# Full attention: the low parts of the probabilities computed by column halves on two engines, in place of alternate whole steps

## The chip, the cores and the metric

The kernel runs on one NeuronCore of one Trainium2 chip. The metric is the device time of one execution in microseconds (us), as the median of several runs.

## The reference

A small language-model tower over x of shape (4, 1024) tokens, width 128, is computed in float32: two layers of windowed attention with a feed-forward block, then a full attention, a top-2-of-8 mixture of experts, a causal grouped attention with rotary embedding, and a top-2-of-16 mixture. The change lies in the full attention alone. Its core, where the kernel treats all 1024 tokens of a batch as one sequence, is:

```
def _L0_attn_ref(input_x, gamma, beta, w_xyz, b_xyz, w_end, b_end):
    ...
    xyz = (xn @ w_xyz + b_xyz).reshape(b, l, 3, h, ch).transpose(2, 0, 3, 1, 4)
    q, k, v = (xyz[0], xyz[1], xyz[2])
    scores = jnp.einsum('bhqc,bhkc->bhqk', q * scale, k)
    attn = jax.nn.softmax(scores, axis=-1)
    z = jnp.einsum('bhqk,bhkc->bhqc', attn, v).transpose(0, 2, 1, 3).reshape(b, l, c)
    z = z @ w_end + b_end
    return input_x + z
```

There are 4 batches and 8 heads of 16 channels.

## The kernel before

The program is a chain of phases; at each `phase_end` all five engines meet. Inside a phase the engines run their own instruction streams, which are written out by hand and tied by counting semaphores. The full attention is one phase, `attn_*` called with the geometry whose mode is "full".

Its work is cut in **units**, one for each batch and head, 32 in all. Four of them stand in the body of a loop (`walk`, slots 0 to 3), and the last four follow the loop. Each unit has 8 **steps** t, one for each block of 128 keys, against all 1024 queries. The work of one step of unit u:

- TensorE, `attn_pe`: two score matmuls with queries on the partitions (L1078), of 512 keys each, for the row maxima of the unit after next; two score matmuls with keys on the partitions (L1114), for step t+3; two products of the values with the high parts (L1142), one for each half of 512 queries; and two with the low parts (L1148). Order in a step: maximum matmul, the two L1114, maximum matmul, the two L1142, the two L1148. Ahead of step 0 it transposes the maxima of the next unit (`turn_max`, L1089).
- VectorE, `attn_dve`: two reductions of 128x512 from PSUM (L1253) for the row maxima, and then, in `rest_of` with `make_rest`, the low part of step t+2 if that step is VectorE's. At a unit's end follow a last reduction (L1260) and, at the next unit's step 0, a negation (L1270). The maxima run through two PSUM banks: matmul number s waits until reduction s-2 has been done.
- ScalarE, `attn_act`: the exponential of 128x1024 scores of step t+3 (L1206), and at a unit's end the copy of the result out of PSUM (L1223).
- GpSimd, `attn_pool`: the low part of step t if that step is GpSimd's; after step 1 the three-way split of the next unit's maxima (`split`, L1034 to L1037, four instructions that wait for one another); after step 5 the value tables of the unit after next (`values`, L1012 to L1017, six instructions).
- SyncE's DMA queue: loads of the next four units' operands, the split maxima to their rows, and the results to memory.

The probability p is a float32 of 32 bits. Its upper 16 bits, read in place, are a bfloat16, the high part (`R["high"]`); the low part `R["rest"]` is p minus the high part, kept as fp32r. All of p, high and rest are rings of four tiles, so a subtraction of step m waits for the exponential of m and for the value products of step m-4. Which engine subtracts is the string `REST_FULL = "vpvpvpvp"`: VectorE (v) the even steps, GpSimd (p) the odd ones, each 128x1024. `rest_no` turns a step into the count to wait for on `rest_v` or `rest_p`. The causal attention has the same code with its own string and with 1024 - 128 t columns in step t.

## Time and profile before

| | us |
|---|---|
| median of 3 runs | 2949.19 (2946.23 to 2951.24) |
| the profiled execution | 2943.78 |
| its span, first to last instruction | 2942.1 |
| outside the span | 1.7 |
| TensorE busy | 2148.7 |
| VectorE busy | 1930.1 |
| GpSimd busy | 1247.7 |
| ScalarE busy | 1137.5 |

Busy times are the sums of an engine's instructions in the profiled execution; matmuls are pipelined and their ends are modelled, so the shares tell less than the starts of the instructions, which are what the timeline gives. The full attention runs from about 1009 us to about 1551 us of the span; the causal attention, from about 2077 us to 2483 us, has the same two kinds of subtraction in other widths. The timeline merges like neighbours: "x2" stands for two instructions, with the time from the first one's start to the second one's end. "L908" is the subtraction on either engine.

### The profile page before, as it was taken

To read this page: it belongs to the slowest core of one execution; us is meant where nothing else is said; L and a number is where in the kernel's file an instruction comes from. 1 tells how busy PE (TensorE), PEld (TensorE's weight loads), DVE (VectorE), ACT (ScalarE), POOL (GpSimd) and SP (SyncE) were. 2 spreads that over 40 slices of the span, in tenths; PEclk is the share of its full clock that TensorE was granted. 3 is DMA by queue.
4 is the path that set the end of the run, shared out by engine and by line. 5 is a ranking of instruction groups with operands and counts; after the bars stand their busy time and mean duration, and the time that the engine had idled before them with its cause. 6 is when DMAs were issued, how large, how long until landed. Compare 5 with 4: busy or idle time off the path is not lost.

```text
span 2942.1 us, 46938 instructions
## 1 busy us (share of the span) xinstructions
PE 2148.7 (73%) x11683; PEld 1240.1 (42%) x11683; DVE 1930.1 (66%) x3880; ACT 1137.5 (39%) x1904; POOL 1247.7 (42%) x1378
## 2 busy tenths in 40 slices
PE   2559957489787799999995269553899996346763
PEld 1347724367544233333331269531344442336662
DVE  3844454645536688888886424367899996786662
ACT  1324533244533155555553034321344444124441
POOL 5310020300202288888885563434455554553134
PEclk9879978799888699999996589766899999566565
DMA  3554310744303511121114233224122223312232
GB/s 84 207 140 114 80 59 12 272 113 115 99 0 127 182 40 40 40 49 40 40 38 139 81 99 98 64 85 171 35 59 55 54 59 77 101 49 83 80 90 72
DMA packets 225859, 253.31 MB, mean 86 GB/s; under 512 B 33255, under 2 KB 159240, under 8 KB 225228
## 3 DMA queue, kind: packets, MB, share of 16 engines
q1 hardware_dynamic: 216492, 232.68, 27.2%
q0 software_dynamic: 9216, 18.89, 2.4%
q8 instruction: 62, 1.02, 0.2%
q14 instruction: 89, 0.72, 0.1%
HBM read 128.31 MB, written 122.32 MB: 85 GB/s over the span
## 4 chain that ended last, share of the span: by engine, by line
PE 39%; DVE 18%; issue 12%; SPq 9%; POOL 8%; DMA 6%; ACT 3%; DVEq 1%; POOLq 1%; ACTq 1%; PEldq 0%
PE bank L1148 6%; PE bank L1078 6%; PE bank L1142 5%; PE bank L1114 4%; SPq L937 4%; PE bank L1842 3%; DVE work L1253 2%; DMA work<-rows_scr 2%; DVE work L459 2%; POOL rows_scr L1700 2%; PE bank L1441 2%; POOL work L651 2%; PE bank L1448 2%; POOL work L1709 2%; DVE work L434 2%
## 5 line engine op out<-in xcount | busy, mean ns | idle before, releaser
L1206 ACT ACTIVATE work<-bank 128x1024 f32<-128x1024 f32 (+2 forms) x704 | 522.1, 742 | 661.3 <-PE bank L1114 343.5
L1253 DVE TENSOR_REDUCE work<-bank 128x1 f32<-128x512 f32 (+1 forms) x896 | 529.9, 626 | 80.1 <-PE bank L1078 58.8
L908 POOL TENSOR_TENSOR r_work<-work 128x1024 fp32r<-128x1024 f32 (+4 forms) x256 | 425.0, 1660 | 239.4 <-ACT work L1206 239.0
L1078 PE MATMUL bank<-work 96*128 96x512 bf16 (+1 forms) x896 | 334.8, 377 | 57.8 <-DMA work<-v_scr 46.6
L908 DVE TENSOR_TENSOR r_work<-work 128x1024 fp32r<-128x1024 f32 (+3 forms) x256 | 296.4, 1158 | 21.2 <-ACT work L1206 19.8
L1142 PE MATMUL bank<-work 128*64 128x512 bf16 (+1 forms) x896 | 276.8, 378 | 27.7 <-ACT work L1219 22.7
L1148 PE MATMUL bank<-r_work,vr_all 128*64 128x512 f32 (+1 forms) x896 | 296.9, 401 | 0.0
L1114 PE MATMUL bank<-work 99*128 99x512 bf16 (+1 forms) x896 | 269.2, 362 | 0.5 <-ACT work L1206 0.5
L1709 POOL DMA_INDIRECT work<-made_scr,work x128 | 126.5, 988 | 279.7 <-DMA made_scr<-work 193.5
L1250 DVE TENSOR_REDUCE work<-bank 96x4 f32<-96x512 f32 x192 | 131.7, 687 | 154.9 <-PE bank L1073 149.1
L651 POOL TENSOR_TENSOR work<-work 128x352 bf16<-128x352 f32 (+2 forms) x80 | 90.6, 1132 | 266.3 <-DVE work L778 266.3
L1078 PEld LDWEIGHTS bank<-work 96*128 96x128 bf16 x896 | 87.2, 97 | 243.2 <-DVE work L1253 136.9
L1001 POOL COPY work<-work 128x192 f32<-128x192 f32 x64 | 22.2, 347 | 357.9 <-PE bank L1134 330.8
L1134 PE MATMUL bank<-work 128*64 128x96 f32 x1536 | 170.3, 255 | 0.0
L1148 PEld LDWEIGHTS bank<-r_work,vr_all 128*64 128x64 f32 x896 | 90.6, 134 | 174.6 <-issue 160.9
L1700 POOL DMA_INDIRECT rows_scr<-work x128 | 128.3, 1002 | 75.1 <-issue 38.4
L1142 PEld LDWEIGHTS bank<-work 128*64 128x64 bf16 x896 | 66.5, 108 | 193.1 <-issue 148.5
L1741 PE MATMUL bank<-ident,work 128*128 128x128 f32 x216 | 57.5, 359 | 115.3 <-DMA work<-rows_scr 113.5
L1134 PEld LDWEIGHTS bank<-work 128*64 128x64 f32 x1536 | 134.1, 138 | 15.1
L1217 ACT ACTIVATE work<-bank 64x384 f32<-64x384 f32 x192 | 92.8, 483 | 79.9 <-PE bank L1134 79.9
L1069 PE MATMUL bank<-band_q,identb 96*96 96x512 bf16 x192 | 82.7, 431 | 52.6 <-DMA work<-v_scr 52.0
L1114 PEld LDWEIGHTS bank<-work 99*128 99x128 bf16 x896 | 88.2, 100 | 47.6 <-issue 6.1
(258 smaller groups left out, 4400.2 us busy)
## 6 DMA issues: line engine op xcount, KB each, us to landing
z_scr<-work SPq DMA_DIRECT2D x384, 64.0 KB, 1.9
work<-z_scr SPq DMA_DIRECT2D x96, 256.0 KB, 4.0
work<-k_stack SPq DMA_DIRECT2D x64, 222.0 KB
work<-q_stack SPq DMA_DIRECT2D x64, 216.0 KB
work<-rows_scr SPq DMA_DIRECT2D x108, 128.0 KB, 2.3
made_scr<-work SPq DMA_DIRECT2D x108, 128.0 KB, 1.8
work<-q_stack SPq DMA_DIRECT2D x64, 192.0 KB
work<-k_stack SPq DMA_DIRECT2D x64, 192.0 KB
```

Of the source, the lines that this page charges most:

```text
L651: pool.tensor_tensor(parts[:, 2, c0:c0 + w], R["f"][:, n % 3, 0:w], parts[:, 1, c0:c0 + w], ALU.subtract).then_inc(S["q"], 1)
L908: eng.tensor_tensor(R["rest"][t % 4][:, lo:T], R["p"][t % 4][:, lo:T], R["high"][t % 4][:, lo:T], ALU.subtract).then_inc(S[name], 1)
L1078: last = pe.matmul(o[:, 0:w], R["q"][0:sr, j, t * P:(t + 1) * P], R["k"][0:sr, j, k0:k0 + w], start=True, stop=True)
L1114: last = pe.matmul(o[:, c0 - half * CH:CH], R["k"][0:er, j, t * P:(t + 1) * P], R["q"][0:er, j, c0:c1], start=True, stop=True)
L1134: last = pe.matmul(bank[0:Z_ROWS, 5 + t, x * g["qt"]:(x + 1) * g["qt"]], R["vf"][:, j % 4, 4 * t + x, :], R["p"][t][:, x * g["qt"]:(x + 1) ...
L1142: pe.matmul(bank[0:Z_ROWS, 6 + half, c0 - half * CH:CH], R["vb"][:, j % 4, t, :], R["high"][t % 4][:, c0:c1], start=(t == 0), stop=(g["mod ...
L1148: last = pe.matmul(bank[0:Z_ROWS, 6 + half, c0 - half * CH:CH], R["vr"][:, j % 4, t, :], R["rest"][t % 4][:, c0:c1], start=False, stop=(g[ ...
L1206: act.activation(o, x, ACT.Exp, scale=SCALE).then_inc(S["exp"], 1)
L1250: ins = v.tensor_reduce(R["m"][0:g["qt"], j % 4, t:t + 4], o[0:g["qt"], :].rearrange("p (t k) -> p t k", t=4), AX_X, ALU.max)
L1253: ins = v.tensor_reduce(R["mh"][:, j % 4, t, k0 // CH:k0 // CH + 1], o[:, 0:w], AX_X, ALU.max)
L1700: pool.indirect_dma_start(out=rows_scr[h], out_offset=row_index(k, t), in_=ln_n[:, t, :], in_offset=None).then_inc(SX[f"placed{h}"], 16)
L1709: pool.indirect_dma_start(out=got_rows[:, r, k, :], out_offset=None, in_=made_scr[h][0:total // HALVES * SLOTS_IN_TILE, :], in_offset=row_ ...
```

## The change

In the full attention each of the 8 steps of a unit is subtracted by both engines: VectorE takes columns 0 to 511, GpSimd columns 512 to 1023. The semaphores `rest_v` and `rest_p` are each raised 8 times in a unit in place of 4. TensorE waits for `rest_v` ahead of the first L1148 matmul and for `rest_p` ahead of the second, in place of one wait ahead of both. Where in the streams the subtractions stand is unchanged: VectorE that of step t+2 after step t's reductions, GpSimd that of step t at step t. The causal attention keeps its string.

```diff
--- before.py
+++ after.py
@@ -57,7 +57,7 @@
 CREDIT = 4
 SLOTS = 4
 
-REST_FULL = "vpvpvpvp"
+REST_FULL = "bbbbbbbb"
 REST_CAUSAL = "vpvpvpvp"
 BIG = 3.0e38
 TWO_ONES = float(np.array([0x3F803F80], np.uint32).view(np.float32)[0])
@@ -115,7 +115,7 @@
         before["oev"] += calls * U * g["evacs"]
         before["z"] += calls * (U // 2) * len(g["z_parts"])
         for who in "vpn":
-            before["rest_" + who] += calls * U * g["rest"].count(who)
+            before["rest_" + who] += calls * U * rests_by(g, who, len(g["rest"]))
         before["mx"] += calls * U * len(max_steps(g))
         before["red"] += calls * U * (len(max_steps(g)) + 1)
         before["sc"] += calls * U * g["steps"]
@@ -129,6 +129,11 @@
 def tiles_in_half(experts):
 
     return (TOP * N // HALVES + experts * (SLOTS_IN_TILE - 1)) // SLOTS_IN_TILE
+
+
+def rests_by(g, who, steps):
+
+    return sum(x == who or (x == "b" and who in "vp") for x in g["rest"][0:steps])
 
 
 def max_steps(g):
@@ -876,11 +881,10 @@
 
             return g["before"]["sc"] + (l * U + g["slots"] * i + j) * g["steps"] + t
 
-        def rest_no(g, l, i, j, t):
-
-            who = g["rest"][t]
-            n = g["before"]["rest_" + who] + (l * U + g["slots"] * i + j) * g["rest"].count(who)
-            return n + g["rest"][0:t + 1].count(who), "rest_" + who
+        def rest_no(g, l, i, j, t, who):
+
+            n = g["before"]["rest_" + who] + (l * U + g["slots"] * i + j) * rests_by(g, who, len(g["rest"]))
+            return n + rests_by(g, who, t + 1)
 
         def following(i, j, t, ahead, steps, slots):
 
@@ -897,16 +901,17 @@
             for j in range(n):
                 body(U // n - 1, j, j < n - 2, j < n - 1)
 
-        def make_rest(eng, S, l, g, i, j, t):
+        def make_rest(eng, S, l, g, i, j, t, who):
 
             R = AB[g["mode"]]
-            n, name = rest_no(g, l, i, j, t)
-            lo = t * P if g["mode"] == "causal" else 0
+            lo, hi = t * P if g["mode"] == "causal" else 0, T
+            if g["rest"][t] == "b":
+                lo, hi = (0, CH) if who == "v" else (CH, T)
             m = step_no(g, l, i, j, t)
             eng.wait_ge(S["exp"], at(m + 1))
             eng.wait_ge(S["pv"], at(m + 1 - 4))
-            eng.tensor_tensor(R["rest"][t % 4][:, lo:T], R["p"][t % 4][:, lo:T], R["high"][t % 4][:, lo:T],
-                              ALU.subtract).then_inc(S[name], 1)
+            eng.tensor_tensor(R["rest"][t % 4][:, lo:hi], R["p"][t % 4][:, lo:hi], R["high"][t % 4][:, lo:hi],
+                              ALU.subtract).then_inc(S["rest_" + who], 1)
 
         def attn_sp(sp, S, l, g):
             R = AB[g["mode"]]
@@ -1038,8 +1043,8 @@
 
             def body(i, j, ahead, more):
                 for t in range(g["steps"]):
-                    if g["rest"][t] == "p":
-                        make_rest(pool, S, l, g, i, j, t)
+                    if g["rest"][t] in "pb":
+                        make_rest(pool, S, l, g, i, j, t, "p")
                     if more and t == 1 and g["late"]:
                         split(i + (j + 1) // g["slots"], (j + 1) % g["slots"])
                     if ahead and t == (0 if g["mode"] == "window" else 5):
@@ -1142,9 +1147,9 @@
                     pe.matmul(bank[0:Z_ROWS, 6 + half, c0 - half * CH:CH], R["vb"][:, j % 4, t, :],
                               R["high"][t % 4][:, c0:c1], start=(t == 0), stop=(g["mode"] == "causal"),
                               skip_group_check=True)
-                n, name = rest_no(g, l, i, j, t)
-                pe.wait_ge(S[name], at(n))
                 for half, c0, c1 in halves:
+                    who = "vp"[half] if g["rest"][t] == "b" else g["rest"][t]
+                    pe.wait_ge(S["rest_" + who], at(rest_no(g, l, i, j, t, who)))
                     last = pe.matmul(bank[0:Z_ROWS, 6 + half, c0 - half * CH:CH], R["vr"][:, j % 4, t, :],
                                      R["rest"][t % 4][:, c0:c1], start=False,
                                      stop=(g["mode"] == "causal" or t == g["steps"] - 1), skip_group_check=True)
@@ -1282,8 +1287,8 @@
                 v.sem_inc(S["split"], 1)
 
             def rest_of(i, j, t):
-                if g["rest"][t] == "v":
-                    make_rest(v, S, l, g, i, j, t)
+                if g["rest"][t] in "vb":
+                    make_rest(v, S, l, g, i, j, t, "v")
 
             def body(i, j, ahead, more):
                 i2, j2 = i + (j + 2) // g["slots"], (j + 2) % g["slots"]
```

## Rows read from the trace of the kernel before

**Rows 1.** The page's own line and its part 1, whole kernel.

```profile
span 2942.1 us, 46938 instructions
...
PE 2148.7 (73%) x11683; PEld 1240.1 (42%) x11683; DVE 1930.1 (66%) x3880; ACT 1137.5 (39%) x1904; POOL 1247.7 (42%) x1378
```

**Rows 2.** Busy time by stretch: full attention, 1300 to 1370 us (columns as its line names them).

```profile
core 0: us, PE busy (x) PEld busy (x) DVE busy (x) ACT busy (x) POOL busy (x), PEclk, DMA share, GB/s
1300.00:1370.00 70.00, 69.27 (x269) 21.68 (x268) 62.64 (x91) 37.97 (x38) 56.98 (x60) 1.00 0.19 43
```

**Rows 3.** Chain that ended last: start us, us, what; first and last of 28 alike.

```profile
1041.25 0.86 DVE r_work L908
...
1500.72 0.85 DVE r_work L908
```

**Rows 4.** Timeline, TensorE, one step: start us, us, engine line op, out<-in, count [idle<-releaser].

```profile
1302.52 0.64 PE L1142 MATMUL bank<-work 128*64 128x512 bf16 x2
...
1303.09 0.68 PE L1148 MATMUL bank<-r_work,vr_all 128*64 128x512 f32 x2
...
1303.61 0.39 PE L1078 MATMUL bank<-work 96*128 96x512 bf16 x1
...
1304.58 0.64 PE L1142 MATMUL bank<-work 128*64 128x512 bf16 x2
```

**Rows 5.** Timeline, VectorE, the same two steps.

```profile
1304.04 1.34 DVE L1253 TENSOR_REDUCE work<-bank 128x1 f32<-128x512 f32 x2 [0.43 <-PE bank L1078]
...
1305.30 1.22 DVE L908 TENSOR_TENSOR r_work<-work 128x1024 fp32r<-128x1024 f32 x1
...
1306.43 1.28 DVE L1253 TENSOR_REDUCE work<-bank 128x1 f32<-128x512 f32 x2
```

**Rows 6.** Timeline, the end of a unit.

```profile
1315.45 0.68 PE L1148 MATMUL bank<-r_work,vr_all 128*64 128x512 f32 x2
1316.01 0.17 DVE L1260 TENSOR_REDUCE work<-work 128x8 f32<-128x16 f32 x1
...
1316.31 0.27 PE L1089 MATMUL bank<-ident,work 128*8 128x128 f32 x1 [0.18 <-DVE work L1260]
...
1316.62 0.28 DVE L1270 TENSOR_SCALAR work<-bank 8x128 f32<-8x128 f32 x1 [0.44 <-PE bank L1089]
...
1316.86 1.34 DVE L1253 TENSOR_REDUCE work<-bank 128x1 f32<-128x512 f32 x2
```

**Rows 7.** Timeline, GpSimd: split chain's first, two subtractions, values chain, next subtraction.

```profile
1300.00 0.28 POOL L1034 CAST work<-work 8x128 bf16<-8x128 f32 x1 [0.56 <-DVE work L1270]
...
1302.66 1.88 POOL L908 TENSOR_TENSOR r_work<-work 128x1024 fp32r<-128x1024 f32 x1
...
1305.65 2.61 POOL L908 TENSOR_TENSOR r_work<-work 128x1024 fp32r<-128x1024 f32 x1 [1.11 <-ACT work L1206]
...
1308.21 0.28 POOL L1012 CAST work<-work 128x128 bf16<-128x128 f32 x1
...
1309.74 1.18 POOL L1015 TENSOR_TENSOR work<-work 128x128 bf16<-128x128 f32 x1 [0.18 <-POOL work L1014]
...
1311.80 1.89 POOL L908 TENSOR_TENSOR r_work<-work 128x1024 fp32r<-128x1024 f32 x1
```

**Rows 8.** Timeline, causal attention: the two engines' subtractions meet (three places).

```profile
2200.73 0.82 POOL L908 TENSOR_TENSOR r_work<-work 128x384 fp32r<-128x384 f32 x1 [2.56 <-ACT work L1206]
2200.77 1.33 DVE L908 TENSOR_TENSOR r_work<-work 128x512 fp32r<-128x512 f32 x1
...
2235.67 1.25 POOL L908 TENSOR_TENSOR r_work<-work 128x640 fp32r<-128x640 f32 x1 [0.69 <-ACT work L1206]
...
2239.53 0.67 DVE L908 TENSOR_TENSOR r_work<-work 128x512 fp32r<-128x512 f32 x1
...
2239.56 1.32 POOL L908 TENSOR_TENSOR r_work<-work 128x384 fp32r<-128x384 f32 x1 [2.63 <-ACT work L1206]
```

**Rows 9.** Busy time by stretch: window attention, 280 to 320 us.

```profile
280.00:320.00 40.00, 36.37 (x377) 28.02 (x375) 20.85 (x49) 19.59 (x41) 2.21 (x7) 1.00 0.46 118
```

## The prediction

> **What bounds the kernel now.** I read the page first, for the whole [rows 1]: no engine is busy all the time, so the bound must be sought in the stage that is changed. Then the busy times by stretch. In the full attention TensorE is busy 69.27 of 70 us at a granted clock of 1.00 (the 2.4 GHz level), VectorE 62.64 (89%) and GpSimd 56.98 (81%) [rows 2]. The reader is to see two things: TensorE has no air, and the two engines that share the subtraction have little. The chain of waits gives the period of a unit: one piece of it returns once in each unit, from 1041.25 to 1500.72, 28 pieces with 27 intervals, so 459.47 / 27 = 17.02 us a unit [rows 3]. The timeline splits that period. One step of TensorE, from L1142 to L1142, is 1304.58 - 1302.52 = 2.06 us, and 8 of them are 16.5 [rows 4]. The other 0.5 us is the unit's end: the last L1148 pair starts at 1315.45, its successor usually starts 0.52 later [rows 4], so at 1315.97, but the transpose L1089 starts at 1316.31 because L1260 came only at 1316.01 [rows 6]. TensorE thus loses 0.34 us to VectorE once a unit, and waits for neither subtraction anywhere in these steps.
>
> **What the subtraction costs on each engine.** VectorE's 128x1024 takes 1.22, and its next instruction starts 1.13 after it (1305.30 to 1306.43) [rows 5]. The causal attention shows 128x512 by itself: 0.67 [rows 8]. Less the same overlap of 0.08 that is 0.59 of VectorE's time. GpSimd's 128x1024 takes 1.88 undisturbed [rows 7]. Its 128x512 does not occur; the widths on either side, 384 at 0.82 and 640 at 1.25 [rows 8], bound it, and halfway is 1.04. The next instruction starts about 0.04 before the end of the last (1311.80 against the following rows), so a half costs GpSimd 1.00.
>
> **What the two engines do to each other.** This decides the case. The GpSimd subtraction that starts at 1305.65, inside VectorE's of 1305.30 to 1306.52, takes 2.61, which is 0.73 more: it moves on at 1306.38, 0.14 before VectorE's end [rows 5, 7]. In the causal attention VectorE's 512 columns starting 0.04 after GpSimd's 384 take 1.33 in place of 0.67, and at the other place, where VectorE is 0.03 ahead, GpSimd takes 1.32 in place of 0.82 [rows 8]. So whoever starts first keeps the other standing until about 0.13 before its end: one half holds 0.54 on VectorE and 0.91 on GpSimd. The reductions, which read PSUM, disturb nobody: GpSimd's 1.88 from 1302.66 lies beside them. Short chain instructions take part as well (L1015 takes 1.18 where it meets a VectorE subtraction, L1012 of the same width 0.28 where it meets none) [rows 7].
>
> The Trainium skill has this as a rule, in "SBUF — State Buffer", section "SBUF: two separate sides": VectorE instructions with two SBUF inputs and GpSimd instructions share a port pair that is an exclusive lock, the first keeps it for the whole instruction and the other fully blocks. The trace agrees that they exclude each other, but shows release some 0.13 us before the end. It speaks against this change, for it doubles how often each side asks. With whole durations in place of 0.91 and 0.54 the waits worked out below would come to some 3 us a unit, which is the second rival's size.
>
> **The change part by part.**
> - TensorE: the same 8 matmuls a step. Added is one wait between the two L1148, that is 256 waits. No row has a wait at that place; the nearest is the step from L1148 to L1078, which has a wait and takes no more than 0.52 for the pair before it [rows 4]. I take nothing, since both halves are ready early (next point). The other end: 2 x 512 columns at 2.4 GHz stream in 0.43, so 0.09 of the 0.52 is something else, and a wait that added as much again would cost 256 x 0.09 = 23 us. A gain from a wait has no reason.
> - Readiness of the low part: VectorE's comes at step t+2's place, a whole step ahead as before. GpSimd's split follows L1270, about 0.8 after L1089, and lasts up to 2.66 [rows 6, 7], then step 2's half takes 1.04, so it is there about 4.5 after L1089; step 2's L1148 start three steps after the 1315.45 of rows 6 and the unit's end of 0.5 later, that is 5.8 after L1089. 1.3 us of cover; when that is gone TensorE waits. Behind the split stand the halves of steps 2 to 5 in GpSimd's queue, behind the values those of 6 and 7.
> - VectorE: 4 x 1.13 = 4.5 us a unit become 8 x 0.59 = 4.7. Its other work: a pair of reductions takes 1.28 less 0.08 when they follow at once, and 1.34 less 0.08 when they had to wait for TensorE, so 1.20 to 1.26 [rows 5]; I take 1.23, times 8 is 9.84. The unit's end (L1260, L1270 and 0.05 between) is 0.47 [rows 6]. Together 9.84 + 4.72 + 0.47 = 15.03 us a unit without any wait for the other engine. That leaves 2.0 of the 17.02 to spare.
> - GpSimd alone: 8 x 1.00 = 8.0; the values chain 3.59 (1308.21 to 1311.80) less the 0.77 for which L1015 stood, 2.8; the split chain 2.66 (1300.00 to 1302.66) less the same stall, 1.9 [rows 7]. Together 12.7, and VectorE's holds are 8 x 0.54 = 4.3: with both, 17.0 of 17.02. GpSimd will therefore be at work, or standing for VectorE, nearly all the time, and VectorE will nearly always find it inside an instruction.
> - The wait W of VectorE that follows. Before, the 1.88 fitted in the 3 us between two of VectorE's holds (2 x 2.06 less 1.09). Now VectorE asks every 1.8 to 2.06 us. If a request falls anywhere in GpSimd's cycle of 1.00 with a hold of 0.91, it waits 0.91 x 0.91 / 2 / 1.00 = 0.41 on average; inside the chains, whose holds are short, about 0.05. Halves are 8.0 / 12.7 = 63% of GpSimd's work, so W = 8 x (0.63 x 0.41 + 0.37 x 0.05) = 2.2 us a unit. What is queued behind a waiting subtraction on VectorE is the next pair of reductions, and TensorE's L1078 waits for these because only two banks serve them.
> - Sum: VectorE's unit becomes 15.03 + 2.2 = 17.23 against 17.02. With 30 units (the last two have no reductions, there VectorE has air) 30 x 0.21 = 6.4 us. The profiled execution's 2943.78 would become 2950.2, and the median, which lies 5.4 above it, 2949.19 + 6.4 = 2955.6. Nothing else moves: the DMAs, ScalarE and the other phases keep their work, and of the split maxima, done some 3.5 us after L1089 and wanted in TensorE's step 5, the transfer has over 6 us. The ends of the pair of reductions (1.20, 1.26) and 0.3 either way in W give 16.7 to 17.8 a unit; below 17 TensorE takes over (next), so this case spans 2948 to 2966.
>
> **The rivals.**
> - *The rhythms mesh, faster.* Engines in lockstep don't meet at random. If GpSimd's halves fall in behind VectorE's (a half needs 0.91 and there are 1.3 to 1.5 us between two holds) W stays under 1.6 and TensorE remains the bound. Then the shorter subtraction in step 6 lets the reductions of step 7 and L1260 come earlier, and the 0.34 us at the unit's end shrinks. L1270 now stands behind a half of VectorE's, which gives some back, so 0.17 to 0.34 a unit: 5 to 10 us, 2939 to 2944. For it: the period before is exactly repeated, unit by unit. Against it: GpSimd has both chains to make up for.
> - *The rhythms clash, slower.* After each of its holds VectorE asks again 1.23 + 0.59 - 0.54 = 1.28 us later. A GpSimd that is behind starts its second half 1.00 after the release and holds it until 1.91, so the request waits 0.63. That decides from the point at which GpSimd is behind in more than four steps of the eight; after the two chains it has five to make up: 5 x 0.63 = 3.2, unit 18.2, 30 x 1.2 = 36 us, 2985. By the skill's page named above (whole durations) the time comes out here too.
> - *TensorE pays for its new wait*: up to 23 us, 2972, as far as VectorE's new pace does not hide it.
> - *TensorE's clock falls* to the 1.2 GHz level with the gaps. Against it: in the window attention the clock is 1.00 with TensorE busy 36.37 of 40 us, 91% [rows 9], and 16.5 of 18.2 is the same share. It would cost hundreds of us.
>
> **How the numbers follow.** The forecast, VectorE just above TensorE's pace: 0.50. Mesh: 0.20. Clash: 0.20. TensorE's wait: 0.08. Clock: 0.02. A difference under 0.2%, 5.9 us, can't be told from none, so the bounds are 2943.3 and 2955.1. Faster: half of mesh, 0.11. Same: the rest of mesh 0.09, half of the forecast 0.26, some of the wait 0.01, together 0.36. Slower: 0.24 + 0.20 + 0.07 + 0.02 = 0.53. The range goes from within mesh to the end of clash, 2942 to 2986.
>
> **What would show it.** In the profile after: GpSimd's 128x512 at 1.04 undisturbed; VectorE's 128x512 in two groups, 0.67 and up to 1.58, with 8 x (mean - 0.67) near 2.2 (W); VectorE's idle time before L1253 for TensorE nearly gone; TensorE's waits for L1253 grown; no wait of L1148 for L908; unit period 17.2. A mean near 0.8 and an earlier L1089 would show mesh, a mean over 1.05 clash. I am wrong if TensorE waits for L908, if the pair L1148 is wider than 0.52 with both halves ready, or if GpSimd's half is far from 1.04.

## The result: 1.8% slower

The changed kernel takes 3001.44 us (median; 3000.22 to 3004.1) against 2950.07 for the kernel before, measured beside it: 51.4 us more, ratio 1.0176 with a 95% interval of 1.0161 to 1.0191. The forecast was 2955.6 with a range up to 2986. The sign was right and the size was not: the time lies even beyond the rival that was called clash (2985).

The page of the kernel after, its own line and part 1, which answer to [rows 1]:

```profile
span 3000.5 us, 47786 instructions
...
PE 2157.8 (72%) x11683; PEld 1245.2 (41%) x11683; DVE 2042.5 (68%) x4008; ACT 1138.5 (38%) x1904; POOL 1236.7 (41%) x1506
```

The span grew by 58.4 us. VectorE is busy 112.4 us more, TensorE only 9 us more. The changed stage alone, in the busy times of the same stretch as [rows 2] (columns as there):

```profile
1300.00:1370.00 70.00, 62.94 (x239) 19.87 (x240) 69.48 (x100) 33.80 (x33) 48.29 (x65) 1.00 0.13 31
```

VectorE went from 62.64 to 69.48 of 70 us and has no air left; TensorE fell from 69.27 to 62.94. The bound has moved from TensorE to VectorE. The granted clock stayed at 1.00, the 2.4 GHz level, so the prediction's rival of a falling clock is out for this kernel. The lines of kernel.py have shifted by five: the subtraction is now L913, the reduction L1258, the maximum matmul L1083, the transpose of the maxima L1094, the split chain L1039 to L1042. From L1094 at 1122.61 to L1094 at 1558.64 lie 23 units, 18.96 us each; it was 17.02.

The grouped lines of the subtraction, 1090 to 1500 us (count, busy us, mean ns):

```profile
L913 DVE TENSOR_TENSOR r_work<-work 128x512 fp32r<-128x512 f32 x174 | 200.0, 1149 | 0.3
L913 POOL TENSOR_TENSOR r_work<-work 128x512 fp32r<-128x512 f32 x176 | 199.5, 1150 | 24.9 <-ACT work L1211 22.2
```

A VectorE half takes 0.67 undisturbed. Its mean is 1.149, so VectorE stands for GpSimd 8 x 0.48 = 3.8 us in a unit. With the prediction's 15.03 us of VectorE's own work that makes 18.9, against 18.96 measured. So of the two terms of that sum the own work was right, and the wait W, which had been put at 2.2, was not.

Where the 3.8 us are, the timeline shows. One unit, behind the split chain (start us, us, engine line op; x4 is four instructions in a row):

```profile
1315.17 0.42 POOL L1042 TENSOR_TENSOR work<-work 8x128 bf16<-8x128 f32 x1 [0.18 <-POOL work L1041]
...
1315.56 4.48 POOL L913 TENSOR_TENSOR r_work<-work 128x512 fp32r<-128x512 f32 x4
...
1316.20 2.94 DVE L913 TENSOR_TENSOR r_work<-work 128x512 fp32r<-128x512 f32 x1
...
1317.43 1.03 ACT L1211 ACTIVATE work<-bank 128x1024 f32<-128x1024 f32 x1 [1.03 <-PE bank L1119]
...
1319.06 1.27 DVE L1258 TENSOR_REDUCE work<-bank 128x1 f32<-128x512 f32 x2
...
1319.80 0.39 PE L1083 MATMUL bank<-work 96*128 96x512 bf16 x1 [1.01 <-DVE work L1258]
```

GpSimd's half of step 2 starts at 1315.56, directly behind L1042, and four halves follow one another. VectorE asks at 1316.20 and gets in only at 2.94 - 0.67 = 2.27 us later, 1318.47: it was passed over at the ends of two GpSimd halves (1316.6 and 1317.6) and served at the end of the third. (The ACT row is step 5's exponential; it is used further down.) Its reductions wait behind it until 1319.06, and TensorE's L1083 starts at 1319.80 after 1.01 us of idle time. The units of the steady stretch are alike: waits of VectorE's eight subtractions of 0, 2.25, 0, 0.1, 0.37, 0.83, 0.27 and 0.02 us from L1094 on. One wait of the eight is nearly 60% of their sum. A single unit came out otherwise, 17.24 us long in place of 18.96:

```profile
1089.28 0.42 POOL L1042 TENSOR_TENSOR work<-work 8x128 bf16<-8x128 f32 x1 [0.18 <-POOL work L1041]
...
1089.75 3.49 POOL L913 TENSOR_TENSOR r_work<-work 128x512 fp32r<-128x512 f32 x3
...
1090.30 1.03 DVE L913 TENSOR_TENSOR r_work<-work 128x512 fp32r<-128x512 f32 x1
...
1092.46 1.32 DVE L913 TENSOR_TENSOR r_work<-work 128x512 fp32r<-128x512 f32 x1
```

Here GpSimd's run of halves began at 1089.75, 0.05 us after L1042's end (1089.70), where it otherwise begins 0.03 before that. VectorE, asking at 1090.30, waited 0.36 and was served at the end of the first half. The last experiments come from this one unit.

Waits in the same stretch (who, for whom: us in total, times, longest), and the unit's end, which answers to [rows 6]:

```profile
PEld bank L1083 <- DVE work L1258: 83.4, 173, 1.5
...
POOL work L1039 <- DVE work L1275: 61.8, 21, 3.0
...
PE bank L1083 <- DVE work L1258: 20.6, 21, 1.0
PE bank L1094 <- DVE work L1265: 14.9, 21, 0.7
```

```profile
1310.88 0.68 PE L1153 MATMUL bank<-r_work,vr_all 128*64 128x512 f32 x2
...
1311.98 0.17 DVE L1265 TENSOR_REDUCE work<-work 128x8 f32<-128x16 f32 x1
1312.16 0.69 DVE L913 TENSOR_TENSOR r_work<-work 128x512 fp32r<-128x512 f32 x1
...
1312.28 0.27 PE L1094 MATMUL bank<-ident,work 128*8 128x128 f32 x1 [0.72 <-DVE work L1265]
...
1312.77 0.27 DVE L1275 TENSOR_SCALAR work<-bank 8x128 f32<-8x128 f32 x1
```

TensorE waits for the reductions; the 21 waits of 1.0 us are the ones just shown. At the unit's end the last low-part pair starts at 1310.88 and L1094 at 1312.28, 1.40 us later; it was 0.86.

### The profile page after: what moved, and what is told of

Read it like the earlier page. It is cut to its first block, busy times and chain, and to the rows that moved or that the text cites. A ratio compares the mean times of both kernels' runs of the same rounds, so it can differ in the third digit from the quotient of the medians.

```text
span 3000.5 us, 47786 instructions
## 1 busy us (share of the span) xinstructions
PE 2157.8 (72%) x11683; PEld 1245.2 (41%) x11683; DVE 2042.5 (68%) x4008; ACT 1138.5 (38%) x1904; POOL 1236.7 (41%) x1506
## 4 chain that ended last, share of the span: by engine, by line
PE 28%; DVE 26%; issue 17%; SPq 9%; POOL 8%; DMA 6%; ACT 3%; DVEq 2%; POOLq 1%; ACTq 1%; PEldq 0%
DVE work L1258 7%; DVE r_work L913 4%; SPq L942 4%; PE bank L1083 3%; PE bank L1847 3%; PE bank L1153 3%; PE bank L1147 3%; PE bank L1119 2%; DMA work<-rows_scr 2%; POOL rows_scr L1705 2%; DVE work L464 2%; PE bank L1446 2%; POOL work L656 2%; PE bank L1453 2%; POOL work L1714 2%
## 5 line engine op out<-in xcount | busy, mean ns | idle before, releaser
L1258 DVE TENSOR_REDUCE work<-bank 128x1 f32<-128x512 f32 (+1 forms) x896 | 524.9, 623 | 42.3 <-PE bank L1083 20.4
L913 POOL TENSOR_TENSOR r_work<-work 128x512 fp32r<-128x512 f32 (+4 forms) x384 | 431.8, 1136 | 233.1 <-ACT work L1211 229.6
L913 DVE TENSOR_TENSOR r_work<-work 128x512 fp32r<-128x512 f32 (+3 forms) x384 | 427.0, 1113 | 18.7 <-ACT work L1211 16.8
L1083 PE MATMUL bank<-work 96*128 96x512 bf16 (+1 forms) x896 | 334.7, 377 | 88.1 <-DMA work<-v_scr 47.1
L1153 PE MATMUL bank<-r_work,vr_all 128*64 128x512 f32 (+1 forms) x896 | 296.9, 401 | 1.2 <-DVE r_work L913 1.2
L1147 PE MATMUL bank<-work 128*64 128x512 bf16 (+1 forms) x896 | 276.5, 378 | 27.3 <-ACT work L1224 22.6
L1083 PEld LDWEIGHTS bank<-work 96*128 96x128 bf16 x896 | 87.0, 97 | 295.2 <-DVE work L1258 185.9
L1153 PEld LDWEIGHTS bank<-r_work,vr_all 128*64 128x64 f32 x896 | 90.5, 134 | 175.7 <-issue 120.5
```

The source lines that it names most:

```text
L913: eng.tensor_tensor(R["rest"][t % 4][:, lo:hi], R["p"][t % 4][:, lo:hi], R["high"][t % 4][:, lo:hi], ALU.subtract).then_inc(S["rest_" + wh ...
L1083: last = pe.matmul(o[:, 0:w], R["q"][0:sr, j, t * P:(t + 1) * P], R["k"][0:sr, j, k0:k0 + w], start=True, stop=True)
L1147: pe.matmul(bank[0:Z_ROWS, 6 + half, c0 - half * CH:CH], R["vb"][:, j % 4, t, :], R["high"][t % 4][:, c0:c1], start=(t == 0), stop=(g["mod ...
L1153: last = pe.matmul(bank[0:Z_ROWS, 6 + half, c0 - half * CH:CH], R["vr"][:, j % 4, t, :], R["rest"][t % 4][:, c0:c1], start=False, stop=(g[ ...
L1258: ins = v.tensor_reduce(R["mh"][:, j % 4, t, k0 // CH:k0 // CH + 1], o[:, 0:w], AX_X, ALU.max)
```

## The experiments

Each time is the median, with the ratio to the kernel before on the same chip. "W" is the sum of VectorE's waits in a unit: the mean duration of its subtractions less the undisturbed one, times their number in a unit.

The recorded expectations name three theories of the long wait. A: VectorE, asking late in a GpSimd half, is passed over as long as GpSimd's next half is ready. B: the long wait is not for GpSimd but for something else at that moment. C: only the number of requests matters.

| kernel | us | ratio (95%) | unit us | W us |
|---|---|---|---|---|
| changed | 3001.4 | 1.0176 (1.0161 to 1.0191) | 18.96 | 3.8 |
| e1_pause | 2970.7 | 1.0085 (1.0064 to 1.0107) | 17.84 | 1.9 |
| e2_one_input | 2941.6 | 0.9980 (0.9968 to 0.9992) | 16.86 | 0 |
| e3_wait_only | 2948.6 | 1.0001 (0.9989 to 1.0013) | | |
| e4_two_each | 3021.0 | 1.0250 (1.0226 to 1.0274) | 19.51 | 3.4 |
| e5_pause_234 | 2952.9 | 1.0021 (1.0012 to 1.0030) | 17.29 | 1.8 |
| e6_between | 3063.8 | 1.0400 (1.0384 to 1.0415) | 20.96 | 2.9 |
| e7_640_384 | 2999.1 | 1.0180 (1.0165 to 1.0196) | 18.83 | 2.9 |
| e8_first_step | 2940.5 | 0.9981 (0.9972 to 0.9990) | 16.86 | 0 |
| e9_gap_before_2 | 2961.1 | 1.0031 (1.0019 to 1.0042) | 17.43 | 2.3 |
| e10_between_gap | 2990.7 | 1.0134 (1.0117 to 1.0151) | 18.42 | 2.4 |
| e11_gap_after_3 | 2987.9 | 1.0115 (1.0098 to 1.0132) | 18.34 | 3.3 |
| e12_cast_before_2 | 3041.4 | 1.0324 (1.0306 to 1.0341) | 20.34 | 4.4 |

Two cautions for reading the table. In e4_two_each, e6_between and e12_cast_before_2 the units differ in length (18.2 to 21.6, 18.5 to 22.6 and 19.2 to 22.0 us), so their means shift by about 0.1 with the units taken. And in these three TensorE's granted clock was not at 1.00 from 1200 to 1500 us: 0.99, 0.92 and 0.96. In the others it was 1.00 there. The times of e6_between and e12_cast_before_2 therefore hold a cost of the clock beside the waits, and W tells more than the time does.

### Is it the two engines at all: one input in place of two

```diff
-            eng.tensor_tensor(R["rest"]..., R["p"]..., R["high"]..., ALU.subtract)
+            if g["rest"][t] == "b" and who == "v":
+                eng.tensor_reduce(R["rest"][t % 4][:, lo:hi], R["p"][t % 4][:, lo:hi].unsqueeze(2), AX_X, ALU.max)
```

> The changed kernel, but VectorE's half is a reduction over an axis of length 1, which reads p alone (one SBUF input in place of two) and writes p itself, not its low part; that part of the computation is left out. Theories A and C (all of the loss is the two engines excluding each other): VectorE's half takes about 0.65 us everywhere, GpSimd's 1.04 everywhere, TensorE is the bound again with a shorter unit's end: unit 16.8 to 17.0 us, time 2939 to 2950 us. Theory B (the wait at step 3 is for something else than GpSimd): it stays, 2990 us or more.

Measured: 2941.55 us. The two groups of halves, VectorE's now a reduction with one SBUF input (count, busy us, mean ns):

```profile
L917 POOL TENSOR_TENSOR r_work<-work 128x512 fp32r<-128x512 f32 x194 | 198.3, 1035 | 51.5 <-ACT work L1215 51.5
...
L914 DVE TENSOR_REDUCE r_work<-work 128x512 fp32r<-128x512 f32 x195 | 131.9, 676 | 0.4
```

0.676 and 1.035 us on average: neither of the two engines stands for the other, with as many instructions, columns and waits on semaphores as in the changed kernel. The edit changes two things at once, the second SBUF input and the operation. VectorE's duration is the same with either (0.67), so what is gone is the waiting: the difference between the two kernels (ratios 1.0176 and 0.9980, about 58 us) is the exclusion of VectorE's two-input subtraction and GpSimd. The time lies in the range of the prediction's first rival (mesh, 2939 to 2944), and the unit is 16.86 us in place of 17.02; but here no request meets another, while mesh meant requests that fall into step. The run rules out theory B.

### TensorE's additional wait

```diff
                 for half, c0, c1 in halves:
+                    if g["mode"] == "full" and half == 1:
+                        pe.wait_ge(S[name], at(n))
                     last = pe.matmul(...)
```

> The kernel before, with one thing added: TensorE waits a second time, between the two L1148 matmuls of the full attention, for the same count of the same semaphore. My step in the prediction: nothing, 2947 to 2953 us, and the pair L1148 to L1078 stays at 0.52 us. The rival (TensorE pays for the new wait): up to 0.09 us each, up to 23 us, 2972 us.

Measured: 2948.59 us, ratio 1.0001. The pair of low-part matmuls, which now carries two waits, and the next maximum matmul:

```profile
1305.70 0.68 PE L1150 MATMUL bank<-r_work,vr_all 128*64 128x512 f32 x2
...
1306.22 0.39 PE L1078 MATMUL bank<-work 96*128 96x512 bf16 x1
```

1306.22 - 1305.70 = 0.52 us, as in [rows 4]. A wait that is already met costs TensorE nothing here: by the interval, 0.9989 to 1.0013, 256 of them cost at most some 4 us, and 23 us are excluded.

### Gaps between GpSimd's halves, everywhere

```diff
                         make_rest(pool, S, l, g, i, j, t, "p")
+                    if g["rest"][t] == "b":
+                        pool.wait_ge(S["rest_p"], at(rest_no(g, l, i, j, t, "p")))
```

> The changed kernel, with one thing added: GpSimd waits for the end of each of its halves before it goes on, so its halves no longer follow each other without a gap. Theory A (hold-over: a request of VectorE that comes late in a GpSimd half is passed over as long as GpSimd's next half is ready): a gap of about 0.17 us appears between GpSimd's halves, VectorE gets in at each, the 2.25 us wait of its subtraction of step 3 falls below 0.9, the sum of VectorE's waits falls from 3.8 to 2 us a unit or less, the unit from 18.96 to 17.0 to 17.4 us, the time to 2950 to 2965 us. Theory B (that wait is not for GpSimd but for something that comes at the same moment, as the exponential of step 5): it stays at 2.2 us, and with GpSimd slower the time is 3000 us or more. Theory C (only the number of requests matters): waits of 0.1 to 0.8 as now, the long one gone or not, and no more than 10 us gained.

Measured: 2970.72 us. VectorE's group, and TensorE's waits for GpSimd's halves:

```profile
L913 DVE TENSOR_TENSOR r_work<-work 128x512 fp32r<-128x512 f32 x184 | 168.0, 913 | 0.4
```

```profile
PEld bank L1155 <- POOL r_work L913: 20.4, 23, 0.9
...
PE bank L1155 <- POOL r_work L913: 13.1, 23, 0.6
```

The mean fell from 1.149 to 0.913, so W halved, and no wait is above 0.9 us. VectorE alone would now give 15.03 + 1.9 = 16.9; the unit is 17.84. Once a unit TensorE waits for a GpSimd half, up to 0.6 us at the matmul. That eight gaps of 0.22 us plus GpSimd's stands for VectorE are more than it had left is the likely reason, not a shown one. The waits fell as theory A said; the time is 6 us above its range.

### Gaps only in the run behind the split chain

```diff
+                    if g["rest"][t] == "b" and t in (2, 3, 4):
+                        pool.wait_ge(S["rest_p"], at(rest_no(g, l, i, j, t, "p")))
```

> The changed kernel; GpSimd waits for its own half only after steps 2, 3 and 4, where its halves ran one into the next and VectorE stood for 2.25 us; elsewhere nothing is added. Theory A (hold-over where the next half is ready and VectorE asks in the last 0.3 us): the 2.25 us wait is gone, VectorE's waits are 2 to 2.8 us a unit, GpSimd is not saturated as it was with pauses everywhere, unit 17.2 to 18.1 us, time 2955 to 2980 us, not above the kernel with pauses everywhere by more than 10. Rival (a pause anywhere only trades one wait for another): 2985 us or more.

Measured: 2952.91 us, ratio 1.0021.

```profile
L913 DVE TENSOR_TENSOR r_work<-work 128x512 fp32r<-128x512 f32 x191 | 171.2, 897 | 0.4
```

Three waits a unit, each of a GpSimd instruction for its own predecessor, take back 46 of the 51 us (ratio 1.0021 in place of 1.0176). VectorE's waits are 0.26, 0.66, 0.5 and 0.35, together 1.8, and the time, 6 us above the kernel before, is what the prediction had given for a VectorE that is always served at the next boundary. That agreement is not the prediction's sum come true: VectorE's 15.03 + 1.8 is 16.8, the unit is 17.29, and where the other 0.5 us go was not followed. The rival (a gap only trades one wait for another) falls, and so does theory C: with as many requests as the changed kernel this one has lost 6 us, not 51.

### The number of instructions or their places

```diff
 make_rest of the kernel before (owners vpvpvpvp)
+            if g["mode"] == "full":
+                eng.tensor_tensor(R["rest"][t % 4][:, 0:CH], ..., ALU.subtract)
+                lo = CH
             eng.tensor_tensor(R["rest"][t % 4][:, lo:T], ..., ALU.subtract)
```

> The kernel before, steps alternating between the engines as there, but each engine does its step as two instructions of 512 columns, one after the other. As many instructions as in the changed kernel, and the old rhythm. Theory A: VectorE's step takes 1.2 us in place of 1.13, GpSimd's 2.0 in place of 1.88, there are pauses between GpSimd's steps, and VectorE is held up rarely: 2948 to 2960 us. Theory C (the number of instructions and requests is what costs): most of the 51 us are here, 2985 us or more.

Measured: 3021.04 us, slower than the change itself; my own theory's 2948 to 2960 was far off. VectorE's first and second half of a step:

```profile
L912 DVE TENSOR_TENSOR r_work<-work 128x512 fp32r<-128x512 f32 x85 | 127.9, 1505 | 0.0
...
L909 DVE TENSOR_TENSOR r_work<-work 128x512 fp32r<-128x512 f32 x85 | 58.4, 687 | 0.0
```

```profile
1304.73 0.65 POOL L1041 TENSOR_TENSOR work<-work 8x128 bf16<-8x128 f32 x1 [0.18 <-POOL work L1040]
...
1305.02 2.90 DVE L912 TENSOR_TENSOR r_work<-work 128x512 fp32r<-128x512 f32 x1
```

The first half is mostly free (0.687), the second takes 1.505 on average: in the moment between VectorE's two instructions GpSimd gets in, and VectorE stands for it. In the two rows the instruction that gets in is the last of the split chain, and VectorE's second half takes 2.90, for GpSimd's halves follow and it is passed over here as well. So cutting an instruction in two opens it to the other engine in the middle, even where the steps alternate. Taken alone this run meets theory C's range (2985 or more); e5_pause_234 is what speaks against C. What the old kernel has, and this one and the changed kernel have not, is long undivided instructions at long intervals.

```diff
 attn_dve, full attention only
-                    for s in now:                       (both reductions)
+                    for s in now[0:1]:
                         maximum(i2, j2, s)
                     ... rest_of(...)
+                    for s in now[1:2]:
+                        maximum(i2, j2, s)
```

> The changed kernel with VectorE's half between the two reductions of a step in place of behind them, so that its requests come 0.6 us earlier against GpSimd's halves; same instructions. Theory A: what a unit costs depends on where the requests fall, so the waits change pattern: no wait of 2 us if the request after the split falls outside the last 0.3 us of a GpSimd half; then 17.2 to 18.2 us a unit, 2955 to 2985 us. Theory C (the number of requests sets the loss, wherever they fall): VectorE's waits sum to 3.8 us a unit as before and the time is 3001 within 8 us.

Measured: 3063.79 us. Where it happens:

```profile
1253.70 0.42 POOL L1042 TENSOR_TENSOR work<-work 8x128 bf16<-8x128 f32 x1 [0.18 <-POOL work L1041]
...
1254.09 4.47 POOL L913 TENSOR_TENSOR r_work<-work 128x512 fp32r<-128x512 f32 x4
...
1254.17 3.49 DVE L913 TENSOR_TENSOR r_work<-work 128x512 fp32r<-128x512 f32 x1
```

VectorE asked 0.08 us after the start of GpSimd's half of step 2, with most of that half ahead, and was passed over at the same places as before, for 3.49 - 0.67 = 2.8 us. So it isn't lateness within a GpSimd half that decides, which is what I had believed from the changed kernel alone. The waits alone don't explain the time: W is 2.9, less than the changed kernel's 3.8, and the unit is 2 us longer. The second reduction now stands behind the waiting subtraction, and the clock fell. Busy times from 1200 to 1500 us (columns as in [rows 2]):

```profile
1200.00:1500.00 300.00, 264.26 (x930) 79.16 (x928) 259.55 (x371) 131.02 (x129) 177.31 (x254) 0.92 0.14 34
```

TensorE was busy 264.26 of 300 us and its granted clock was 0.92, so it spent part of each stretch at the 1.2 GHz level, where the changed kernel had 1.00. This is the prediction's clock rival, in another kernel. How much of the time is the clock's is taken up again with e10_between_gap, below.

```diff
-                lo, hi = (0, CH) if who == "v" else (CH, T)
+                lo, hi = (0, CH + P) if who == "v" else (CH + P, T)
```

> The changed kernel with the columns divided 640 for VectorE and 384 for GpSimd. GpSimd's halves take 0.82 in place of 1.04 and are 1.8 us a unit less, so it catches up sooner after its chains and runs without a gap for a shorter stretch; VectorE's take 0.81 in place of 0.67, 1.1 us a unit more. Theory A: the long wait shrinks with the run (below 1.6 us or gone), the sum of waits falls by more than the 1.1 us that VectorE gains in work: 2975 to 2998 us. Rival (VectorE is the bound and has 1.1 us a unit more to do): 3001 + 30 x 1.1 = 3034 us.

Measured: 2999.11 us.

```profile
L913 DVE TENSOR_TENSOR r_work<-work 128x640 fp32r<-128x640 f32 x174 | 203.0, 1167 | 0.4
```

VectorE's instruction takes 0.81 undisturbed, so W is 8 x 0.357 = 2.9 us. The waits fell by 0.9, VectorE's work rose by 1.1, and the sum stayed. The longest wait was 1.75 us: the rest of one GpSimd instruction of 0.82 and two more. Theory A's direction is right (1.75 in place of 2.25) and its sizes are not: it wanted a longest wait below 1.6 and a gain above the 1.1, and the time is 1 us above its range.

### What sets the passing over off

With the lone unit above, a new theory H: VectorE is passed over through the whole run if the run starts directly behind its predecessor, and is served at the next boundary if the run starts after a gap.

```diff
                         split(i + (j + 1) // g["slots"], (j + 1) % g["slots"])
+                        pool.wait_ge(S["split"], at(first(g, l) + g["slots"] * i + j + 2))
```

> The changed kernel; GpSimd waits once a unit, for the end of the split chain's last instruction (L1042), so that its half of step 2 no longer starts 0.03 us before that instruction's end. Steps 2 to 5 still follow one another without a gap. Theory H (VectorE is passed over through the whole run if the run follows L1042 without a gap, and is served at the next boundary if there is a gap): the 2.25 us wait is gone, no wait above 0.9, unit 17.1 to 17.5 us, 2950 to 2962 us. Theory L (it is passed over at any boundary between halves where it asks late in a half): some long wait stays or moves, 2975 us or more.

Measured: 2961.14 us, ratio 1.0031.

```profile
1260.72 0.42 POOL L1042 TENSOR_TENSOR work<-work 8x128 bf16<-8x128 f32 x1 [0.18 <-POOL work L1041]
...
1261.37 4.93 POOL L913 TENSOR_TENSOR r_work<-work 128x512 fp32r<-128x512 f32 x4 [0.23 <-POOL work L1042]
...
1261.75 1.21 DVE L913 TENSOR_TENSOR r_work<-work 128x512 fp32r<-128x512 f32 x1
...
1264.08 1.32 DVE L913 TENSOR_TENSOR r_work<-work 128x512 fp32r<-128x512 f32 x1
```

One gap of 0.23 us a unit, ahead of the run; the four halves still follow one another, and now VectorE is served at the end of the first (1.21 - 0.67 = 0.54) and of the third (0.65). W is 2.3 and the unit 17.43, near the 2.2 and 17.23 of the prediction.

The same line in the kernel with the subtraction between the reductions:

> The kernel in which VectorE's half stands between the two reductions (3064 us), with the same one gap behind the split chain. Theory H: the waits of 2.5 to 2.8 us, which there began 0.09 or 0.45 us into GpSimd's half of step 2, are gone: below 3000 us. Theory L or any theory in which the moment of VectorE's request decides: nothing or little is gained, above 3030 us.

Measured: 2990.71 us, ratio 1.0134 in place of 1.0400, with no wait above 0.8 us. VectorE's group:

```profile
L913 DVE TENSOR_TENSOR r_work<-work 128x512 fp32r<-128x512 f32 x179 | 173.2, 967 | 0.0
```

The moment at which VectorE asks is quite another in this kernel, and the same gap again removes the long waits. Theory H holds in both. The 73 us that the gap gives back are more than these waits, though: W went only from 2.9 to 2.4 us a unit, and the granted clock, 0.92 without the gap, is 1.00 with it. With the gap the unit is 18.42, 1.0 above VectorE's 15.03 + 2.4; without it the unit is 20.96, 3.0 above 15.03 + 2.9. So the order of the instructions costs about 1.0 us a unit, and by this estimate some 2 go with the fallen clock; that all of them are the clock's isn't shown.

```diff
+                    if g["rest"][t] == "b" and t == 3:
+                        pool.wait_ge(S["rest_p"], at(rest_no(g, l, i, j, t, "p")))
```

> The changed kernel with GpSimd waiting for its own half after step 3 alone. Theory H: VectorE is passed over at the end of step 2's half, as now, and is served at the gap: its long wait is 0.3 + 1.0 = 1.25 to 1.35 us in place of 2.25, the sum of its waits falls by about 0.5 to 1 us a unit, 2970 to 2992 us. Theory L: about the same here; this run tells how far one gap in the middle goes against one at the beginning.

Measured: 2987.9 us.

```profile
1271.60 2.03 POOL L913 TENSOR_TENSOR r_work<-work 128x512 fp32r<-128x512 f32 x2
...
1272.25 1.93 DVE L913 TENSOR_TENSOR r_work<-work 128x512 fp32r<-128x512 f32 x1
...
1273.85 2.23 POOL L913 TENSOR_TENSOR r_work<-work 128x512 fp32r<-128x512 f32 x2 [0.22 <-POOL r_work L913]
```

VectorE asks at 1272.25, is passed over at the end of step 2's half and served at the gap behind step 3's: 1.93 - 0.67 = 1.26 us, in place of 2.25. The other waits of the unit rose to 0.65 three times, so W fell only from 3.8 to 3.3.

The last run asks whether the gap is needed, or only some other instruction ahead of the row:

```diff
                         split(...)
+                        pool.tensor_copy(dump[:, :], mean_w[:, :])
```

> The changed kernel; behind the split chain's last instruction (L1042, 8 partitions, two inputs) GpSimd makes one more cast of 128x128 into a tile that nobody reads, and waits for nothing. Its half of step 2 then follows a cast without a gap, as its half of step 6 does, behind which VectorE is served at the next boundary. Theory P (what goes ahead of the run decides, not the missing gap): VectorE is served at the next boundary, the wait is 0.3 to 0.9, unit 17.3 to 17.7 us, 2955 to 2968 us, as with the gap. Theory G (the missing gap behind the chain decides, whatever stands there): the wait stays at 2 us or more, 2995 us or more.

Measured: 3041.39 us. The last instruction of the split chain (here L1043), the additional cast, the run, and VectorE:

```profile
1251.42 0.42 POOL L1043 TENSOR_TENSOR work<-work 8x128 bf16<-8x128 f32 x1 [0.18 <-POOL work L1042]
...
1251.79 0.28 POOL L1051 CAST dump<-mean_w 128x128 bf16<-128x128 f32 x1
1252.04 4.02 POOL L914 TENSOR_TENSOR r_work<-work 128x512 fp32r<-128x512 f32 x4
...
1252.45 4.16 DVE L914 TENSOR_TENSOR r_work<-work 128x512 fp32r<-128x512 f32 x1
...
1253.69 1.02 ACT L1213 ACTIVATE work<-bank 128x1024 f32<-128x1024 f32 x1 [1.04 <-PE bank L1121]
...
1256.02 0.74 POOL L1018 CAST work<-work 128x128 bf16<-128x128 f32 x1
```

The cast joins the row without a gap, and so does the run behind it. In this unit VectorE is passed over at three ends and waits 4.16 - 0.67 = 3.5 us, up to the end of the fourth half; L1018, which follows without a gap too, has to stand (0.74 in place of 0.29). Of the 27 units with a long wait 20 are of this kind; in the other 7 it is 2.3 to 2.4 us, as in the changed kernel. Theory P falls: an additional instruction ahead of the run doesn't help, a gap does. Theory G, as far as it goes, holds. Not all of the time is waiting: 15.03 + 4.4 is 19.4, the mean unit 20.34, and the clock was 0.96.

**What ends the passing over.** The rows of ACT shown for the changed kernel and for this one tell it. They are step 5's exponential, without which GpSimd's fourth half can't start. In the changed kernel it ends at 1318.46, 0.13 us before the third half does (1318.59), and VectorE is served there. In the unit just shown it ends at 1254.71, 0.36 us before the third half does (1255.07), and VectorE is passed over there too. The two kinds of units of this run divide in the same way: in the 7 units the exponential ends 0.16 to 0.18 us before the end of the third half, in the 20 units 0.25 to 0.36. In the changed kernel it is 0.13 or less in all 28 units with the long wait, and in e6_between and e7_640_384 it is less still or the exponential ends after the half. So VectorE, once passed over, gets in at the first end at which GpSimd's next half became ready late, and theory H's "through the whole run" holds only up to there. This is read from the traces; no run moved the exponential on purpose. It doesn't say when the passing over begins: in e9_gap_before_2 the exponential for step 3's half ends at 1259.92, 2.5 us before the end of step 2's half, and VectorE is served between the two.

### A version that beats both

```diff
-REST_FULL = "vpvpvpvp"
+REST_FULL = "bpvpvpvp"
```

> The kernel before with only step 0 of each unit divided by columns, the others alternating as before (5 requests of VectorE a unit in place of 8). VectorE's half in step 6 ends 0.55 us earlier, so the last reductions and L1260 come earlier and TensorE's 0.34 us at a unit's end shrinks; no half of VectorE stands behind L1260. If GpSimd's additional 1.0 us a unit fits in its slack and meets no request of VectorE late in an instruction: 0.2 to 0.3 us a unit saved, 2940 to 2946 us. If they meet: 2950 to 2975 us.

Measured: 2940.49 us against 2946.88, ratio 0.9981, interval 0.9972 to 0.9990: faster than the kernel before by a small but clear margin. The end of a unit:

```profile
1313.79 0.70 DVE L913 TENSOR_TENSOR r_work<-work 128x512 fp32r<-128x512 f32 x1
...
1315.69 0.68 PE L1153 MATMUL bank<-r_work,vr_all 128*64 128x512 f32 x2
1315.96 0.17 DVE L1265 TENSOR_REDUCE work<-work 128x8 f32<-128x16 f32 x1
...
1316.26 0.27 PE L1094 MATMUL bank<-ident,work 128*8 128x128 f32 x1
```

VectorE's subtraction ahead of the last reductions takes 0.70 in place of 1.22, so L1094 starts 0.57 after the last pair, where it was 0.86 [rows 6]. That is 0.29 us at this place; the whole unit went from 17.02 to 16.86, 0.16 less. VectorE has four subtractions a unit (not five, as I wrote), and they hardly ever wait.

## Why the prediction was wrong

- **What bounds the kernel before**: right. TensorE with 0.34 us lost at each unit's end; e8_first_step took 0.29 back at that place, 0.16 in the whole unit.
- **Durations of the halves**: right. 0.67 and 1.04 (1.035 on average in e2_one_input).
- **VectorE's own 15.03 us a unit**: right. 15.03 + 3.83 is 18.9, against 18.96; with e9_gap_before_2, 15.03 + 2.3 against 17.43.
- **TensorE's added wait at nothing**: right (e3_wait_only). The other end, 23 us, is excluded.
- **Readiness of the low parts**: right in the changed kernel. The profile puts 64 of the 174 idle times ahead of L1153's weight loads down to VectorE's half, 27.5 us in all, but at 0.43 us each they are no longer than those put down to nothing (47.2 in 110), and no matmul of L1153 waits. With gaps everywhere it no longer holds.
- **The wait W = 2.2 us a unit**: this is the step that failed. It took for granted that a waiting VectorE is served when GpSimd's current instruction ends. Of the collisions in [rows 7] and [rows 8] only one, at 2200.77, has VectorE waiting for GpSimd, and that GpSimd subtraction had begun after 2.56 us of idle time. Served at its end VectorE was, although GpSimd's next instruction followed there without a gap:

```profile
2201.50 0.75 POOL L1012 CAST work<-work 128x128 bf16<-128x128 f32 x1
```

One row that began after a gap could not show what a row that begins without one does. Behind the split chain each of GpSimd's next halves is ready well before its predecessor ends, and VectorE was passed over twice: one wait of 2.25 us for which no row of before had a like. W measured 3.8. Where gaps restore the assumption, W is 1.8 to 2.4. That this agrees with the 2.2 is in part luck: the 2.2 is the mean of a random meeting, and the meetings are not random, for the same eight waits return within 0.05 us unit after unit.
- **GpSimd at work or standing nearly all the time** (17.0 of 17.02): too high. It was so 48.29 of 70 us, 69%, and five of VectorE's eight requests waited 0.1 us or more. The two misses have opposite signs: a GpSimd with fewer meetings than thought, and one meeting that lasted far longer.
- **The clash rival** had the right bound (VectorE, behind GpSimd after its chains) and the wrong mechanism: five waits of 0.63. Measured were one of 2.25, one of 0.83 and 0.76 in all the others. Its 3.2 us were too small by 0.6.
- The range had its upper end from that rival. It should have had one from the question of how long VectorE can be kept out at all, and the prediction had the numbers for it: GpSimd three or four halves of 1.0 us behind.
- The Trainium skill's page "SBUF — State Buffer", section "SBUF: two separate sides", says that the first one keeps the port pair for its whole instruction. The runs agree that the two engines exclude each other, and that a VectorE instruction with one SBUF input doesn't take part (e2_one_input: 0.676 us, no wait). They show that "the whole instruction" can become several instructions of GpSimd in a row, and ends about 0.13 us early (VectorE got in at 1318.47, the third half ended at 1318.59).

## What to carry to other kernels

Where VectorE and GpSimd both work on SBUF with two inputs, count requests and look at the gaps, not at the columns: halving the instructions left the work the same and cost 51 us, and with few long ones at long intervals TensorE waited for neither engine's subtraction. If VectorE is the engine near the bound, don't let GpSimd have a row of ready instructions in front of it; a single wait of GpSimd for its own predecessor, at the head of the row, was worth 40 us here. Divide only the instruction that stands ahead of something late. And read the granted clock beside every time: e6_between and e12_cast_before_2 were slower than their waits explain, and in both it had fallen.

## What was unexpected in the hardware

- VectorE can be passed over at the ends of GpSimd's instructions if these form a row that began without a gap: behind L1042 it waited for the rest of one half and two more (2.25 us), in e12_cast_before_2 for the rest of one and three more (3.5 us). Wherever VectorE was passed over, GpSimd's next half starts 0.031 to 0.034 us before the end of its predecessor; in the rows of e9_gap_before_2, where it is served, mostly 0.036 to 0.043 (a few at 0.034 and 0.035).
- In such a row it is let in at the first end at which GpSimd's next half became ready late: 0.18 us or less before that end it was served, 0.25 or more it was passed over. In e12_cast_before_2 VectorE also got in between the fourth half and L1018, which followed without a gap; why there is open.
- A row that begins after a gap stays open to VectorE although its members follow one another without gaps. So does the row behind the values chain (L1022, then steps 6 and 7), which starts 0.04 before L1022's end. Why this one stays open and the one behind L1042 doesn't is open: e12_cast_before_2 shows that a cast ahead of it isn't enough.
- Between two subtractions of VectorE that follow each other directly GpSimd can get in (e4_two_each: the second takes 1.505 on average).
